# Attention by whole tiles with late normalisation in a four-layer decoder on one core

**Profiler page.** One profiled execution on the slowest core, in us unless ns is written; L12 is line 12 of the kernel. 1 busy time (PEld: TensorE's weight loads), 2 busy tenths in 40 slices (PEclk: granted clock), 3 DMA queues, 4 the chain that ended last, 5 costly groups with the idle time before them and its releaser, 6 DMA issues. The chain is left out here.

```text
span 2946.6 us, 39273 instructions
## 1 busy us (share of the span) xinstructions
PE 2337.8 (79%) x12748; PEld 1558.5 (53%) x12749; DVE 1288.9 (44%) x3036; ACT 1135.0 (39%) x4117; POOL 925.2 (31%) x912
## 2 busy tenths in 40 slices
PE   2899996895299949999899779999731688858797
PEld 1677773453155526667567546666411466547554
DVE  1566665663011135565322157777556001155543
ACT  0567671110033307777422146667300222134332
POOL 1666663332211114444200023334300223217500
PEclk9899997997599969999999889999755899975699
DMA  5000000000511130000000200000030333233101
GB/s 161 15 9 16 9 1 25 0 0 27 209 40 38 40 97 16 14 10 2 31 0 0 39 26 16 8 8 1 1 116 1 130 86 88 56 116 102 45 0 57
DMA packets 82762, 121.98 MB, mean 41 GB/s; under 512 B 12044, under 2 KB 66095, under 8 KB 79024
## 3 DMA queue, kind: packets, MB, share of 16 engines
q1 hardware_dynamic: 72768, 103.06, 10.9%
q0 software_dynamic: 9552, 16.95, 2.5%
q10 hardware_dynamic: 288, 0.00, 0.0%
HBM read 89.42 MB, written 31.48 MB: 41 GB/s over the span
## 5 line engine op out<-in xcount | busy, mean ns | idle before, releaser
L571 ACT ACTIVATE a_p<-a_s_ps,a_negm 128x128 f32<-128x128 f32 x1536 | 537.9, 386 | 0.4 <-DVE a_negm L434 0.4
L348 POOL TENSOR_TENSOR a_p<-a_p,a_rec 128x512 f32<-128x512 f32 x384 | 391.0, 1039 | 440.6 <-DVE a_rec L438 440.6
L571 ACT ACTIVATION_READ_ACCUMULATOR a_p<-a_s_ps,a_negm 128x1 f32 x1536 | 349.4, 227 | 0.0
L434 DVE TENSOR_REDUCE a_negm<-a_s_ps 128x4 f32<-128x512 f32 x384 | 253.0, 686 | 124.1 <-PE a_s_ps L696 119.8
L160 PE MATMUL f_h_ps<-f_xT,f_w 128*128 128x512 f32 x512 | 226.0, 600 | 8.8 <-DVE f_w2q L112 4.5
L612 PE MATMUL a_oy_ps<-a_pT,a_vp 128*32 128x128 f32 x3072 | 204.3, 276 | 27.6 <-DVE x_sb L511 27.6
L696 PE MATMUL a_s_ps<-a_kM,a_qT 32*128 32x256 f32 x1536 | 220.0, 404 | 2.6 <-ACT a_p L571 1.8
L707 PE MATMUL a_pT_ps<-c_ident,a_p 128*128 128x128 f32 x1536 | 206.2, 275 | 4.4 <-POOL a_p L348 4.1
L707 PEld LDWEIGHTS a_pT_ps<-c_ident,a_p 128*128 128x128 f32 x1536 | 177.5, 141 | 50.5 <-issue 26.1
L612 PEld LDWEIGHTS a_oy_ps<-a_pT,a_vp 128*32 128x32 f32 x3072 | 153.6, 110 | 63.0 <-DVE x_sb L511 37.5
L137 ACT ACTIVATE f_h<-f_h_ps,f_b 128x512 f32<-128x512 f32 (+1 forms) x128 | 88.0, 687 | 256.1 <-PE f_h_ps L160 256.1
(11 more groups left out here) (344 smaller groups left out, 4059.6 us busy)
## 6 DMA issues: line engine op xcount, KB each, us to landing
ce_w<-in_f_w SPq DMA_DIRECT2D x16, 1024.0 KB, 8.2
a_cT<-in_ctxT SPq DMA_DIRECT2D x16, 512.0 KB, 4.0
ga_nm<-neg_max_dram SPq DMA_DIRECT2D x64, 128.0 KB, 3.1
slot_rows<-pad SPq DMA_DIRECT2D x13, 387.0 KB, 10.7
ro_xs<-slot_rows SPq DMA_DIRECT2D x39, 129.0 KB, 2.1
rows_dram<-rows SPq DMA_DIRECT2D x4, 1056.0 KB, 12.0
x_sb<-in_x SPq DMA_DIRECT2D x4, 1024.0 KB, 11.6
ro_wg<-in_f_gate SPq DMA_DIRECT2D x1, 4096.0 KB, 13.6
```

The lines of the kernel that those rows point to most:

```text
L348: G_.tensor_tensor(p[:, n % 3, k, :, :], p[:, n % 3, k, :, :], rec[:, n % 3, k, :].unsqueeze(2).to_broadcast([P, 4, S]), ALU.mult).then_in ...
L434: V.tensor_reduce(negm[:, n % 3, k, :], s_ps[:, i, :, :], AX.X, ALU.max, negate=True).then_inc(s["negm"], 1)
L571: e = nc.scalar.activation(p[:, n % 3, k, a, :], s_ps[:, 2 * h + k, a, :], ACT.Exp, bias=negm[:, n % 3, k, a:a + 1], accum_out=ssum[:, n % ...
```

**Old kernel.**

| | us |
|---|---|
| median of 3 runs | 2943.19 (2943.18 to 2946.99) |
| profiled execution, its own time | 2948.26 |
| span of the profile | 2946.6 |
| TensorE busy (matmul) | 2337.8 (79%) |
| VectorE busy | 1288.9 (44%) |
| ScalarE busy | 1135.0 (39%) |
| GpSimd busy | 925.2 (31%) |
| exponentials (16 a tile) from 147.3 to 440.0 us, layer 0 | 419 |
| from 1178.6 to 1420.0 us, layer 1 | 389 |
| from 1767.8 to 2060.0 us, layer 2 | 409 |

**Task.**

```python
scores = jnp.einsum('bhqd,bhkd->bhqk', query, key_) / jnp.sqrt(jnp.float32(D_K))
scores = scores + rel_bias.transpose(2, 0, 1)[None]      # layer 2 alone
scores = jnp.where(mask, scores, -1000000000.0)          # layer 2 alone
attn = jax.nn.softmax(scores, axis=-1)
x = jnp.einsum('bhqk,bhkd->bhqd', attn, value)
x = x.transpose(0, 2, 1, 3).reshape(batch, seq_len, H * D_K)
return x @ w_o.T
...
x = x + jnp.tanh(g_xattn[2]) * _L2_xattn_ref(_layernorm(x, axis=-1), ctx_1024, ctx_1024, mask_Bx1xSxS2_bf1, ...)
```

**Patch.** The loop runs over whole tiles. All four banks of s_ps are written together, two head pairs of four row strips, once all exponentials of the tile before are done. The exponentials are taken without an accumulated sum; p is transposed and weighed without being normalised. GpSimd adds up p by halves three times (fold1, fold2, fold3: 64, 32 and 16 columns a head), VectorE sums the last 16 columns and inverts, GpSimd widens the 16 reciprocals to 256 columns, TensorE transposes these (rec_turn), and VectorE multiplies the attention output, which ScalarE has copied from PSUM, by them. VectorE copies one of the four transposed banks in layer 0, two in layer 1 and none in layer 2; ScalarE copies the others. In layer 2, bias and maximum are one tensor_tensor_reduce a head: it writes the negated sum and the minimum of it. The units of the next chunk come in another order. The diff is cut; of the functions that it replaces, the old text stands in the listing above and most of the removed lines are left out here.

```diff
...
+        negm = sb("negm", [P, 2, 4, 4])
+        p = sb("p", [P, 2, 4, 4, S])
+        fold1 = sb("fold1", [P, 4, 4, S // 2])
+        fold2 = sb("fold2", [P, 4, 4, S // 4])
+        fold3 = sb("fold3", [P, 4, 4, S // 8])
+        ssum = sb("ssum", [P, H])
+        rec = sb("rec", [P, H])
+        wide = sb("wide", [P, H, HD])
+        pT = sb("pT", [P, 2, 4, 4, P])
+        o_sb = sb("o_sb", [P, KD, P])
...
+        rT_ps = y_ps.rearrange("p (j t) -> p j t", j=KD)
...
-            plan = (("v0",), ("x0",), ("x1",), ("p0", "v1"), ("p1", "t0"), ("p2", "t1"), ("p3", "t2"), ("t3",))
+            plan = (("x0", "x1", "p0", None), ("v0", "t0", "p1", None), ("v1", "t1", "p2", None), ("p3", "t2", None, "t3"))
+            order0 = ["v0", "v1", "x0", "x1", "p0", "p1", "t0", "p2", "t1", "p3", "t2", "t3"]
         else:
-            plan = (("k0",), ("k1",), ("v0",), ("v1",), ("x0",), ("x1",), ("q0",), ("q1",))
-        order = [u for group in plan for u in group]
+            plan = (("x0", None, "k0", None), ("x1", None, "k1", None), ("q0", None, "q1", None), ("v0", None, "v1", None))
+            order0 = ["k0", "k1", "v0", "v1", "x0", "x1", "q0", "q1"]
...
+            def halve(u, h):
+                pool.wait_ge(s["prob"], 4 * u + 2 * h + 2)
+                if u:
+                    pool.wait_ge(s["fold2"], u)
+                two = slice(2 * h, 2 * h + 2)
+                G_.tensor_tensor(fold1[:, two, :, :], p[:, u % 2, two, :, 0:S // 2], p[:, u % 2, two, :, S // 2:S], ALU.add).then_inc(s["fold1"], 1)
+
+            def quarter(u):
+                pool.wait_ge(s["fold1"], 2 * u + 2)
+                if u:
+                    pool.wait_ge(s["fold3"], u)
+                G_.tensor_tensor(fold2[:, :, :, :], fold1[:, :, :, 0:S // 4], fold1[:, :, :, S // 4:S // 2], ALU.add).then_inc(s["fold2"], 1)
+                pool.wait_ge(s["fold2"], u + 1)
+                if u:
+                    pool.wait_ge(s["ssum"], u)
+                G_.tensor_tensor(fold3[:, :, :, :], fold2[:, :, :, 0:S // 8], fold2[:, :, :, S // 8:S // 4], ALU.add).then_inc(s["fold3"], 1)
+
+            def widen(u):
+                pool.wait_ge(s["rec"], u + 1)
+                if u:
+                    pool.wait_ge(s["rT_ps"], u)
+                G_.tensor_copy(wide[:, :, :], rec[:, :].unsqueeze(2).to_broadcast([P, H, HD])).then_inc(s["wide"], 1)
...
+            def shift(u, i):
+                dve.wait_ge(s["s_ps"], 4 * u + i + 1)
+                if u >= 2:
+                    dve.wait_ge(s["prob"], 4 * u + i - 7)
+                if rel is None:
+                    V.tensor_reduce(negm[:, u % 2, i, :], s_ps[:, i, :, :], AX.X, ALU.max, negate=True).then_inc(s["negm"], 1)
+                    return
+                for a in range(4):
+                    head = 8 * (a // 2) + 2 * i + a % 2
+                    r = V.tensor_tensor_reduce(out=s_ps[:, i, a, :], in0=s_ps[:, i, a, :], in1=rel_sb[:, head, :], op0=ALU.add, op1=ALU.min,
+                                               scale=-1.0, scalar=3e38, accum_out=negm[:, u % 2, i, a:a + 1])
+                r.then_inc(s["negm"], 1)
+
+            def sums(u):
+                dve.wait_ge(s["fold3"], u + 1)
+                if u:
+                    dve.wait_ge(s["rec"], u)
+                V.tensor_reduce(ssum[:, :].rearrange("p (j i e) -> p i j e", j=KD, e=2),
+                                fold3[:, :, :, :].rearrange("p i (j e) s -> p i j e s", j=KD), AX.X, ALU.add).then_inc(s["ssum"], 1)
+
+            def reciprocals(u):
+                dve.wait_ge(s["ssum"], u + 1)
+                if u:
+                    dve.wait_ge(s["wide"], u)
+                V.reciprocal(rec[:, :], ssum[:, :]).then_inc(s["rec"], 1)
+
+            def pT_out(u, i):
+                dve.wait_ge(s["pT_ps"], 4 * u + i + 1)
+                if u >= 2:
+                    dve.wait_ge(s["o_ps"], u - 1)
+                V.tensor_copy(pT[:, u % 2, i, :, :], pT_ps[:, i % 2, :, :]).then_inc(s["pT0"] if i % 2 == 0 else s["pT1"], 1)
+
+            def oT_out(t):
+                dve.wait_ge(s["o_sb"], t + 1)
+                if t:
+                    dve.wait_ge(s["y_ps"], t + yb)
+                V.tensor_tensor(oT[:, :, :], o_sb[:, :, :], rT_ps, ALU.mult).then_inc(s["oT"], 1)
...
+                live = 0 <= u < B
+                if live:
+                    shift(u, 0)
+                    shift(u, 1)
+                if 0 <= u - 1 < B and dve_turns(2):
+                    pT_out(u - 1, 2)
+                if live:
+                    shift(u, 2)
+                if 0 <= u - 2 < B:
+                    oT_out(u - 2)
+                if live:
+                    shift(u, 3)
+                work(ch, units[0])
+                if live and dve_turns(0):
+                    pT_out(u, 0)
+                if 0 <= u - 1 < B:
+                    sums(u - 1)
+                for t in norms_at(u):
+                    norm(t)
+                if 0 <= u - 2 < B:
+                    residual(u - 2)
+                work(ch, units[1])
+                if 0 <= u - 1 < B:
+                    reciprocals(u - 1)
+                for t in stats_at(u):
+                    stats(t)
+                work(ch, units[2])
+                for t in stats_at(u):
+                    means(t)
+                work(ch, units[3])
...
+            def o_out(t):
+                act.wait_ge(s["o_ps"], t + 1)
+                if t:
+                    act.wait_ge(s["oT"], t)
+                copy(o_sb[:, :, :], o_ps).then_inc(s["o_sb"], 1)
+
+            def exponents(u, i):
+                act.wait_ge(s["negm"], 4 * u + i + 1)
+                if u >= 2:
+                    act.wait_ge(s["pT_ps"], 4 * u + i - 7)
+                    act.wait_ge(s["fold1"], 2 * u + i // 2 - 3)
+                for a in range(4):
+                    e = nc.scalar.activation(p[:, u % 2, i, a, :], s_ps[:, i, a, :], ACT.Exp, scale=(1.0 if rel is None else -1.0), bias=negm[:, u % 2, i, a:a + 1])
+                e.then_inc(s["prob"], 1)
+
+            def pT_out(u, i):
+                if 0 <= u < B and not dve_turns(i):
+                    act.wait_ge(s["pT_ps"], 4 * u + i + 1)
+                    if u >= 2:
+                        act.wait_ge(s["o_ps"], u - 1)
+                    copy(pT[:, u % 2, i, :, :], pT_ps[:, i % 2, :, :]).then_inc(s["pT0"] if i % 2 == 0 else s["pT1"], 1)
...
+                    exponents(u, 0)
+                pT_out(u - 1, 2)
+                if 0 <= u - 2 < B:
+                    o_out(u - 2)
+                if live:
+                    exponents(u, 1)
+                pT_out(u - 1, 3)
+                if live:
+                    exponents(u, 2)
+                work(ch, units[0])
+                if live:
+                    exponents(u, 3)
+                pT_out(u, 0)
+                work(ch, units[1])
+                pT_out(u, 1)
+                work(ch, units[2])
+                work(ch, units[3])
...
+            def masked(u):
+                if u == 0:
+                    pe.wait_ge(s["madd"], 2)
+                else:
+                    pe.wait_ge(s["prob"], 4 * u)
+                for i in range(4):
+                    nc.tensor.matmul(s_ps[:, i, :, :], ident_b[:, :], madd[:, u:u + 1, :].to_broadcast([P, 4, S]), start=True, stop=False)
+
+            def scores(u):
+                ch, cols = u // CT, slice(u % CT * P, (u % CT + 1) * P)
+                if u:
+                    pe.wait_ge(s["prob"], 4 * u)
+                if rope:
+                    pe.wait_ge(s["turned_dve"], u + 1)
+                elif u % CT == 0:
                     pe.wait_ge(s["q_act"], KD * ch + KD)
                     pe.wait_ge(s["k_dve"], KD * ch + KD)
...
                 for j in range(KD):
...
+                    for i in range(4):
                         rows = slice(HP * i, HP * i + HP)
                         last = nc.tensor.matmul(s_ps[:, i, 2 * j:2 * j + 2, :], qT[rows, ch % 2, j, cols], kM[rows, ch % 2, j, :, cols],
                                                 start=(rel is None), stop=(rel is None or j == KD - 1))
                         if j == KD - 1:
                             last.then_inc(s["s_ps"], 1)
 
...
+            def p_turn(u, i):
+                pe.wait_ge(s["prob"], 4 * u + i + 1)
+                if u or i >= 2:
+                    pe.wait_ge(s["pT0"] if i % 2 == 0 else s["pT1"], 2 * u + i // 2)
+                for a in range(4):
+                    last = nc.tensor.transpose(pT_ps[:, i % 2, a, :], p[:, u % 2, i, a, :], ident[:, :])
+                last.then_inc(s["pT_ps"], 1)
+
+            def weigh(t):
                 ch = t // CT
...
+                if t % CT == 0:
                     pe.wait_ge(s["v_act"], 2 * ch + 2)
...
+                pe.wait_ge(s["pT0"], 2 * t + 2)
+                pe.wait_ge(s["pT1"], 2 * t + 2)
                 for j in range(KD):
                     for e in range(2):
...
+                        for i in range(4):
```

(148 more changed lines are left out.)

42 lines of the change are left out of this document (3 added, 39 removed).

**Predicted.** TensorE was taken to bound the three attention phases: 4.4 us a tile becomes about 2.7, transposes add about 0.3, net 1.4; with the masked layer's loop, 2.9 us over three layers, times 32, 93 us: 2850 us, range 2785 to 2930.

**Outcome.** Run time went down by 0.87%.

The changed kernel takes 2919.32 us, median of 4 runs (2915.6 to 2922.33), beside 2945.09 us before in 4 runs. The ratio is 0.9913, interval 0.9897 to 0.9929: 26 us faster (0.9%), where 93 us were forecast. The profiled execution has a span of 2920.6 us.

A forecast was written before the change was run, and what follows sets the result against it.

The forecast's parts named there:

- tiles of 10.1, 8.9 and 10.6 us: Attention phases of the three layers: forecast tile times after the change, 2.9 us less over the three, times 32, 93 us.
- the loop: Unmasked layers: scores 1.1, maximum 0.7, about 6 us of ScalarE, about 8.3 us a tile, below TensorE's 8.5 to 9.8.
- full clock: Attention phases before the change: TensorE taken as busy for 93 to 97% of their steady stretches at full clock.
- TensorE bounded the phases: Three attention phases before the change: TensorE sets the pace, at 11.2, 9.9 and 11.4 us a tile, 1,040 us in all.
- the 2.7 us of the forecast: Scores and weighting on TensorE: four strips overlap nearly as two do, so 4.4 us a tile becomes about 2.7.
- the slower end it named: TensorE overlaps no more than two strips; additions cost 0.5 us a tile, 48 us in all: 2991 us; slower, chance 0.12.
- forecast 1.4: TensorE's net saving a tile, in us, after about 0.3 us for two added transposes of the widened reciprocals.
- the mask's matmuls in the loop: Masked layer: they bring the loop to 10.3 us a tile, where it eats part of the gain.
- VectorE's one-instruction form, whose forerunner the forecast held to lie off the path: Masked layer: the 694 ns addition and its maximum become four short instructions; these lie off the path before the change.

**Why the prediction was right in direction and wrong in size.**

The forecast was 2850 us, 93 us less than before: tiles of 10.1, 8.9 and 10.6 us in layers 0, 1 and 2. The kernel took 2919 us, 26 us less, with tiles of 12.70, 9.04 and 10.07 us. That lies inside the stated range of 2785 to 2930 us, but little more than a quarter of the gain came. A tile is one batch row, 32 of them a layer.

**The main cause.** Layer 0, the one with rotations, is more than the whole miss of 69 us. It was forecast 35 us shorter and became 41.1 us longer; layer 1 gained the 32 us of its forecast, and layer 2 gained 37.4 us where 26 were forecast. With layer 0 alone put back to the old function, the kernel took 2877.9 us, 2.2% less than before. Layer 0 is slower because its tiles now run in a closed loop: exponentials, the remaining projection units through one PSUM bank, scores, maximum, exponentials. With two sets of score banks the next scores could be written while ScalarE took exponentials; with one, what stands between the last exponential and the next scores is added to the tile. The trace shows this loop, and taking things out of it shortened the tile, as follows; that the second set alone would open it was not tried.

**Its largest part.** VectorE works through its list in order, and the sum of the folded exponentials stood ahead of the copy that empties the projection bank. It waited up to 5.22 us for GpSimd, and the bank, TensorE, the scores and ScalarE (8.58 us idle) waited with it. Moving this one sum behind the copies, with all folds still done, gave back 32.6 us of layer 0's 393.7, the fall of the clock that hung on it included. Issuing the scores ahead of the last two units gave back 16.5 us more, which leaves 11.12 us a tile, below the 11.37 before. The Trainium skill, in TensorE: Matmul & The Clock Gate, Architectural detail (the array is 16x 32x32), calls the queues of VectorE and ScalarE strict FIFO. The trace agrees, with kM's input ready at 325.15 us and the copy starting at 328.05.

**The step that failed.** The prediction named the loop, and put it at scores 1.1, maximum 0.7 and about 6 us of ScalarE, and at 8.3 us in all, below TensorE's 8.5 to 9.8, so that TensorE would still set the pace. Its terms add up to 7.8, not 8.3, but the step that failed is what it left out, namely all that stands between exponentials and scores in each engine's list: up to three units through one bank, the waits for folds and rotations on GpSimd, and the two turned reciprocals (0.38 us). The loop took 12.70 us a tile in layer 0, with ScalarE busy for 6.9 of them. In layer 0's trace between 150 and 500 us ScalarE waited for maxima 121.7 us in 28 tiles, 4.3 us a tile, where the sum allowed 1.8. That ScalarE's own time lies in the loop was measured: summing by its accumulator in layer 0 added about 1.4 us a tile of ScalarE work and took 134 us off GpSimd, and the layer got 16.9 us longer, not shorter; beside the kernel with the sum moved late the tile went from 11.65 us to 13.24, at a granted clock of 0.86 instead of 0.92.

**The clock.** While TensorE stood idle for 3 to 4 us at a time its granted clock fell, to a mean of 0.86 in layer 0 (0.98 before); behind an idle stretch of 3.46 us it was 0.50 of full speed, the lower of its two levels, from 305 to 307 us, and the scores took 1.85 us instead of 1.15 and the weighting 1.94 instead of 1.08. This adds to the loop; with the sum late and the scores ahead, the mean rose to 0.93 and TensorE's busy time in layer 0 fell from 300.0 to 279.7 us. How much of the 49 us that these two gave back came by way of the clock is not separated. The forecast had counted on full clock.

**What held, in part.** That TensorE bounded the phases before fits its 92 to 96% busy in each layer, and the four strips overlap: scores and weighting of a tile take 1.15 and 1.08 us where two halves took 4.4, so the 2.7 us of the forecast were 2.2, and the slower end it named, strips that overlap only in twos, did not come. TensorE's busy time fell by 46 and 52 us in layers 1 and 2 (1.5 and 1.7 us a tile, forecast 1.4). Layer 1 came out within 0.14 us a tile, though its pace was no longer TensorE's, so the fit is in part luck. Layer 2, forecast at 10.6 us with the mask's matmuls in the loop, came to 10.07: the forecast added 2.0 us to the loop for them, and in the trace the four took 1.03; ScalarE is busy there for 73% and waits for maxima for most of the rest, 71.0 us in 28 tiles, so it is the loop that sets the pace. That TensorE no longer does was tested: with scores and weighting issued for two strips and then for the other two, 0.46 us more of weighting a tile lengthened layer 2 by nothing and layer 1 by 2.4 us in all. VectorE's one-instruction form, whose forerunner the forecast held to lie off the path of the kernel before, lies on the path of the changed one: with bias and maximum in two instructions again, layer 2 took 17.9 us longer. The forecast had no gain for it.

**What stays open.** With both reorderings layer 0 took 344.6 us, where 10.1 us a tile would be 313. Moving the rotations ahead in GpSimd's order did not bring that back; it made the layer 24.8 us longer, with TensorE waiting up to 4.5 us for rotations that now stood behind folds, and VectorE's sum waiting for folds again. A further part of layer 0's loss, up to 9.7 us, may lie in twelve normalisations, in six pairs, that ran beside GpSimd's rotations: a pair took some 2.35 us instead of 0.73, ahead of the copy that frees the bank. No run took them away. Nor was the new order of the projection units in layer 0 tried without the rest of the change. Whether another order of GpSimd's work, or a second projection bank, would remove the rest was not tried. What the joined strips alone are worth in layers 1 and 2 is not isolated either.

**What to carry to other kernels.**

When a double-buffered stage becomes single-buffered to save the bounding engine's time, add up the whole way from its last read to its next fill, with every instruction that stands in between in any engine's list, and not only the stage's own work. In such a loop an engine that is busy for two thirds of the time can be on the path. Look at each in-order engine for a wait whose result nobody needs yet ahead of a copy that somebody waits for: here moving one such wait was worth 32.6 us of the layer.

**What was not expected of the hardware.**

VectorE's normalisation of a 128x256 tile from SBUF took 401 to 409 ns each time in layer 0 before, and 401 to 1417 ns after:

```profile
L434 DVE TENSOR_SCALAR a_xn<-x_sb,a_mv,a_rstd x24: 401/709/1417, 118.3 to 405.6; 128x256 f32<-128x256 f32 x24
```

In layer 0 it has a mean of 808 ns between 150 and 500 us, in VectorE's list ahead of the copy that frees the bank. All twelve slow ones ran beside GpSimd's rotations, two additions of 1.27 us in a row; the twelve that took about 0.40 us ran while GpSimd did nothing. With the folds taken away and the sums in ScalarE's accumulator the mean was 892 ns, so the folds are not what slows them in the changed kernel. When the rotations were moved ahead in GpSimd's order, the normalisations ran beside folds instead, and the mean was 1134 ns. The Trainium skill, SBUF — State Buffer, under Who interferes with whom, says that a tensor_scalar can take the port pair shared with GpSimd, and that the later one is then blocked for the whole instruction. The trace fits that: the longest, 1417 ns, is less than 405 and one rotation addition's 1270 together. No run here isolates it.

A burst of 16 score instructions on four strips took 1.16 us in pair order and 1.15 us in turn, but the 32 weighting instructions, each writing one column strip, took 1.54 against 1.08 us. Exponentials of 128 columns start 0.34 us apart with an accumulator read and 0.25 us apart without. A tensor_tensor_reduce of 128 columns is traced as 327 ns and a read of 142 ns, and one starts every 0.25 us.
